# A graph layer's edge pipeline: turning, sums and zeroing moved to other ticks and another engine

### What is the reference?

```python
h = relu(layernorm(x))
agg = segment_sum(relu(h[src]), dst)
x = x + relu(relu((h + agg) @ W1 + b1) @ W2 + b2)          # layer 0
h = relu(layernorm(x))
Q, K, V = relu(h @ Wq + bq), h @ Wk + bk, h @ Wv + bv      # 8 heads of 8
hidden = V * hopwise[0]
for hop in range(3):
    if hop == 0:                                           # state M: 8 x 8 per head
        Kj = relu(K[row] + ef)
        M = segment_sum(norm * outer(Kj, V[row]), col)
    else:
        M = segment_sum(norm * M[row], col)
    H = einsum(Q, M); H = H / max(1, rms(H))
    hidden = hidden + hopwise[hop + 1] * H
x = x + hidden
```

### What was edited?

In the second half of the edge stage the turning of a group, and with it its copy, products and new rows, comes one tick earlier (the first group's turn stands at the end of its tick). The square of the new rows moves from the tick before their sums into the tick of the sums, and these sums go behind the other sums of the tick. `C0` and all that follows is two ticks earlier. The four state buffers are zeroed by ScalarE, ahead of its copy of the carry, where VectorE did it after its work on the slots.

```diff
-S0 = B0 + 4
-C0 = B0 + AU + 11
+S0 = B0 + 3
+C0 = B0 + AU + 9
...
-X1_STAT = {us[-1] + 9 + B0: us for us in X1_PAIRS}
+X1_STAT = {us[-1] + 7 + B0: us for us in X1_PAIRS}
...
# ScalarE
-                us = X1_STAT.get(g + 1)
+                us = X1_STAT.get(g)
                 if us is not None:
                     act.wait_ge(x1_e, us[-1] + 1)
                     pb, some = x1p[us[0] % R1E // 2], of_pair(us[0], us)
                     act.activation(pb[:, 1, some, :], pb[:, 0, some, :], ACT.Square).then_inc(squared2_e, 1)
...
+                if 0 < g - 4 - B0 < AU:
+                    copy_turned_edges(g - 4 - B0)
                 u = g - 5 - B0
-                if 0 <= u < AU:
-                    act.wait_ge(turned_e, u + 1)
-                    wait(act, mm1_e, u)
-                    act.activation(hT1e[:, :], pte[:, 0:W], ACT.Copy).then_inc(copied_e, 1)
-                u = g - 6 - B0
...
+                if g == B0 + 4:
+                    copy_turned_edges(0)
...
                 if g == D0 - 1:
+                    act.wait_ge(wn_set, len(NORMS))
+                    for b in range(4):
+                        act.activation(mg[b][:, :, :].rearrange("p k c -> p (k c)"), epsc[:, 0:1].to_broadcast([P, EH * MW]),
+                                       ACT.Copy, scale=0.0).then_inc(mg_zero, 1)
                     act.wait_ge(carried, 1)
                     act.activation(crow[:, :], pQz[:, :], ACT.Copy).then_inc(crow_set, 1)
...
# TensorE
-                u = g - 7 - B0
+                u = g - 6 - B0
                 if 0 <= u < AU:
                     ten.wait_ge(relued_e, u + 1)
...
-                u = g - 6 - B0
+                u = g - 5 - B0
                 if 0 <= u < AU:
                     ten.wait_ge(copied_e, u + 1)
...
+                if 0 < g - 4 - B0 < AU:
+                    turn_edges(g - 4 - B0)
...
+                if g == B0 + 4:
+                    turn_edges(0)
...
# VectorE
-                    if us is not None:
-                        some = of_pair(us[0], us)
-                        vec.wait_ge(squared2_e, X1_NO[us[0]] + 1)
-                        own.add(vec.tensor_reduce(q[:, 0:2, E2 + some.start:E2 + some.stop],
-                                                  x1p[us[0] % R1E // 2][:, :, some, :], AX.X, ALU.add))
                     if m2 is not None:
...
+                    if us is not None:
+                        some = of_pair(us[0], us)
+                        vec.wait_ge(squared2_e, X1_NO[us[0]] + 1)
+                        own.add(vec.tensor_reduce(q[:, 0:2, E2 + some.start:E2 + some.stop],
+                                                  x1p[us[0] % R1E // 2][:, :, some, :], AX.X, ALU.add))
                     own.sync()
...
-                u = g - 7 - B0
+                u = g - 6 - B0
                 if 0 <= u < AU:
                     vec.wait_ge(mm2_e, u + 1)
...
-                    for b in range(4):
-                        vec.memset(mg[b][:, :, :], 0.0).then_inc(mg_zero, 1)
```

More of the change, by code:

```diff
@@ L322, in out_bank @@
             return pvd if m < DE else bank[2]
-        LATE = len([t for t in DENSE_TICKS if t + 10 <= B0 + 7])
+        LATE = len([t for t in DENSE_TICKS if t + 10 <= B0 + 6])
         pte, pae, pbe = bank[4], bank[5], bank[7]
@@ L493, in _ @@
                     sync.dma_start(dense_rows(out, m), rd[m % 2][:, :, :]).then_inc(out_kept[m % 2], 16)
-                u = g - 8 - B0
+                u = g - 7 - B0
                 if 0 <= u < AU:
@@ L645, in normalise, with copy_turned_edges @@
                 return ins
+            def copy_turned_edges(u):
+                act.wait_ge(turned_e, u + 1)
+                wait(act, mm1_e, u)
+                act.activation(hT1e[:, :], pte[:, 0:W], ACT.Copy).then_inc(copied_e, 1)
             act.wait_ge(cleared, 1)
@@ L864, in rows_out, with turn_edges @@
                     ins.then_inc(done, 1)
+            def turn_edges(u):
+                e = u + AU
+                ten.wait_ge(normed_e, e + 1)
+                ten.wait_ge(s_set, u + 1)
+                if u == 0:
+                    ten.wait_ge(fixed, 64)
+                    ten.wait_ge(counted, CU)
+                wait(ten, copied_e, u)
+                for j in range(EH // 2):
+                    c = slice(j * P, (j + 1) * P)
+                    ten.matmul(pte[:, c], h0e[e % 4][:, 2 * j:2 * j + 2, :], ident[:, :], start=True, stop=False,
+                               skip_group_check=True)
+                    for k in range(2):
+                        t = 2 * j + k
+                        ins = ten.matmul(pte[k * D:(k + 1) * D, c], ag[:, u * EH + t, :],
+                                         sel[u % 2][:, t * P:(t + 1) * P], start=False, stop=(k == 1),
+                                         skip_group_check=True)
+                ins.then_inc(turned_e, 1)
             def head_sum(hop, m, r):
```

### Where does the old version spend its time?

How to read it: one execution, slowest core, us unless ns; L and a number is a source line. 1 busy time by engine, 2 the same in 40 slices (tenths; PEclk the granted TensorE clock), 3 DMA queues, 4 the chain that set the end, 5 groups by cost and what they waited for, 6 DMA issues and landing times. The chain is left out here.

```text
span 1664.4 us, 22235 instructions
## 1 busy us (share of the span) xinstructions
PE 1282.9 (77%) x5842; PEld 797.2 (48%) x5842; DVE 1411.9 (85%) x2657; ACT 1091.3 (66%) x2992; POOL 1191.9 (72%) x1185
## 2 busy tenths in 40 slices
PE   4888888889888477778827777785778889888673
PEld 3666666566666344455513233332333335555452
DVE  6888988899998479999989999994656678999994
ACT  4998998699999555555535555545777766555552
POOL 7777777777775177777637777766766776777776
PEclk8999999899999789988868999987999899888997
DMA  4455554476666379999957888884433465666660
GB/s 135 101 129 116 128 128 123 119 173 163 161 152 147 95 221 333 324 334 320 331 192 281 317 301 309 305 304 114 114 114 108 116 181 160 177 178 176 173 173 16
DMA packets 282083, 313.84 MB, mean 189 GB/s; under 512 B 169105, under 2 KB 198665, under 8 KB 269670
## 3 DMA queue, kind: packets, MB, share of 16 engines
q1 hardware_dynamic: 225030, 246.39, 48.0%
q0 software_dynamic: 56928, 66.04, 15.7%
HBM read 214.54 MB, written 161.32 MB: 226 GB/s over the span
## 5 line engine op out<-in xcount | busy, mean ns | idle before, releaser
L608 POOL DMA_INDIRECT state<-state_hop,slot_of_src x392 | 392.0, 1000 | 135.4 <-issue 112.6
L870 PE MATMUL bank<-product,ident 128*128 128x512 f32 (+1 forms) x800 | 383.8, 638 | 128.0 <-DVE product L1237 127.8
L795 ACT ACTIVATE bank<-state,norm 128x512 f32<-128x512 f32 x392 | 254.6, 681 | 163.8 <-DMA state<-state_hop,slot_of_src 131.0
L1237 DVE TENSOR_TENSOR product<-bank,queries 128x512 f32<-128x512 f32 x392 | 263.0, 691 | 104.5 <-ACT bank L795 99.7
L870 PEld LDWEIGHTS bank<-product,ident 128*128 128x128 f32 x800 | 161.2, 206 | 344.1 <-issue 186.5
L584 POOL DMA_INDIRECT row_of_src<-node_rows,pos_int x196 | 195.3, 996 | 103.6 <-issue 58.2
L570 POOL DMA_INDIRECT x_edges<-in_x,dst_tiles x196 | 205.9, 1051 | 59.9 <-issue 58.8
L570 POOL DMA_INDIRECT x_edges<-in_x,src_tiles x196 | 199.9, 1020 | 62.6 <-issue 56.7
L624 POOL DMA_INDIRECT out<-rows,dst_out x196 | 192.4, 982 | 67.8 <-issue 53.3
L1443 DVE SCALAR_TENSOR_TENSOR acc<-acc,same_as_before,bank 128x512 f32<-128x512 f32 x196 | 146.5, 748 | 10.9 <-ACT bank L795 10.3
L1231 DVE SCALAR_TENSOR_TENSOR acc<-acc,same_as_before,bank 128x512 f32<-128x512 f32 x196 | 148.0, 755 | 0.0
(11 more groups left out here) (224 smaller groups left out, 2858.3 us busy)
## 6 DMA issues: line engine op xcount, KB each, us to landing
state_hop<-acc SPq DMA_DIRECT2D x96, 1024.0 KB, 4.7
x_nodes<-in_x SPq DMA_DIRECT2D x49, 256.0 KB, 4.6
src_row<-in_src_row SPq DMA_DIRECT2D x49, 256.0 KB, 3.6
out<-out_rows SPq DMA_DIRECT2D x49, 256.0 KB
dst_row<-in_dst_row SPq DMA_DIRECT2D x49, 256.0 KB, 3.5
kv_rows<-kv SPq DMA_DIRECT2D x49, 256.0 KB
gg<-head_sums SPq DMA_DIRECT2D x98, 128.0 KB
kv_back<-kv_rows SPq DMA_DIRECT2D x49, 256.0 KB
```

What stands on the lines that cost most here:

```text
L608: pool.indirect_dma_start(out=mg[u % 4][:, k, :], out_offset=None, in_=d_m[hop - 1], in_offset=bass.IndirectOffsetOnAxis(ap=sidx[:, t:t + ...
L795: act.activation(pw[t % len(pw)][:, :], mg[u % 4][:, k, :], ACT.Copy, scale=wn12[:, t:t + 1]).then_inc(weighted, 1)
L870: ins = ten.matmul(ph[:, 0:k * D].rearrange("p (c j) -> p c j", j=HD), ident[:, :], part, start=(r == 0), stop=(r == HD - 1))
L1237: vec.tensor_tensor(ihj(pr[u // 2 % 2][:, u % 2 * EH + t % EH, :]), ihj(pw[t % len(pw)][:, :]), over_j(Q[:, t, :]), ALU.mult).then_inc(mul ...
```

### How long did it take before?

| | before |
|---|---|
| median of three runs | 1671.82 us (1668.5 to 1673.7) |
| profiled execution, time | 1666.23 us |
| its span | 1664.4 us |
| VectorE / TensorE / ScalarE / GpSimd busy, share of the span | 85% / 77% / 66% / 72% |
| ScalarE busy, 400 to 480 us | 75.40 of 80 us |
| ScalarE busy, 300 to 310 us | 3.47 of 10 us |
| ScalarE busy, 540 to 560 us | 16.45 of 20 us |

### Did it help?

The edit cost 0.52% of the run time.

| | before | after |
|---|---|---|
| median of 20 runs each | 1667.77 us (1661.75 to 1678.09) | 1676.40 us (1670.63 to 1683.97) |
| ratio to before, 95% interval | 1 | 1.0052 [1.0035, 1.0069] |
| span of the profiled execution | 1664.4 us | 1670.7 us |
| first turn of the second half (TensorE) | 300.92 | 301.39 |
| last new rows stored (SyncE) | 568.89 | 577.27 |

The change makes the kernel 0.52% slower. The forecast of no change was wrong, though 1676.4 us lies in its range. The last four lines of the table are marks in us, each from one profiled execution. By them the loss arises between the first turn and the last store: 267.97 us before, 275.88 us after, +7.9 us. From the first gather of the next stage to that of the hop it is 284.56 us before and 284.35 us after.

A forecast was written before the change was run, and what follows sets the result against it. The prediction took ScalarE as close to full in the second half of the edge stage, with only idle time to win or lose. Terms 4 - 5 + 1 + 0 gave 0 us: 1671 us, range 1662 to 1679.

The forecast's parts named there:

- The start: Start of the second 49 groups of edges: the turned copy may hold ScalarE longer, plus 1 us.
- The steady stretch: Some 22 tick pairs: ScalarE waits for VectorE's factors once the square moves, up to 9 us, 4 to 5 refilled: plus 4.
- The drain: End of the edges: two light ticks of 2 to 3 us fall away, ScalarE still does their work: minus 5 us.
- The zeroing: Carry's copy: ScalarE's zeroing delays it 0 to 2 us, VectorE's no longer stands beside the put: minus 1 to plus 1, taken as 0.

### Why the forecast of no change was wrong

**Main cause.** The change put idle time into the second half of the edge stage in two places, worth more than the shorter end gives back. In that stage all engines follow one list of ticks, and ScalarE is close to full (75.40 of 80 us busy). The larger part is the turning one tick earlier: with it and the zeroing on ScalarE, the first copy and the first compare moved so that they held no engine, and the square and sums in their old ticks, the output of the last dense tile (tick 102, counted from the first turn) came 8.6 us later and the ratio was 1.0029 [1.0012, 1.0046]. The smaller part is the square: with nothing but the square of the new rows moved into the tick of their sums, and these sums put last in it, the same output came 3.8 us later, and the ratio was 1.0037 [1.0020, 1.0055] (medians 1676.24 and 1670.96 us). In the whole change it came 12.4 us later, the sum of the two, the end gave back 4.5 us, and the ratio was 1.0052 [1.0035, 1.0069].

**The start: forecast plus 1 us, measured plus 5.7 us. This is the step that failed.** The forecast saw only ScalarE's copy of the first turned tile held longer. What counts is TensorE: one more product and one more turn stand ahead of the dense tile's product right after a 6 us wait. That product came 4.1 us later, and the output of tick 56, the first dense tile behind the first turn, 5.7 us later. Keeping VectorE and ScalarE from being held there changed none of it (+5.65 us at tick 56). With the chain moved a tick earlier only from group 24 or group 4 on, the extra step cost 3.5 us each time, and the start stayed at its old length. So about 3.5 us is the price of squeezing two steps into one tick.

The other 2.1 us go with the low clock and the gaps at the start: granted clock 0.55 in place of 0.68 over the first 12 us. The added product and turn took 3.55 us there at 0.50 (304.62 to 308.17 us), and the same instructions 1.91 us in the kernel before at 1.00 (313.09 to 315.00 us). With the gap of 0.48 us in front of them this makes 2.1 us, an estimate from these rows. A kernel with the same early turn but the square in its old tick, whose clock stayed at 0.50 until 325 us, lost 7.3 us by tick 56 instead of 5.7; up to there its instructions are those of the changed kernel. That the clock makes up all of the 2.1 us was not isolated.

**The steady stretch: forecast plus 4 us, measured plus 6.7 us from tick 56 to 102.** The forecast said that ScalarE's square of 0.63 us had filled the time in which VectorE makes the factors, and that about half of the loss is refilled. That was right in kind and size: ScalarE's wait for the factors rose from 2.7 to 10.0 us in 340 to 545 us, its wait for the turned tile fell from 5.5 to 2.6 us, and the square moved alone cost 3.8 us by tick 102. Not forecast is that the drain, from the last dense output to the last store, became 1.5 us longer by it. The forecast had no term for the other 2.9 us: the early turn alone lost them behind tick 56, in steps of 1.3 us at ticks 70 to 74 and 1.8 us at ticks 94 to 100. The two kernels that took the extra step at group 4 or 24 lost nothing lasting there. In the changed kernel the granted clock is 0.93 over the 76 us from 12 us after the first turn, against 0.98 before, with one stretch of 0.50 at 365 to 370 us; with the early turn alone it is 0.98. What makes these steps stays open.

**The drain: forecast minus 5 us, measured minus 4.5 us.** From the last dense output to the last store the time fell from 14.61 to 10.12 us. The size is right, but the forecast did not see that the shorter end is paid for at the start: a chain one tick earlier for its last group has one more step in an early tick. With the chain moved in the middle of the stage 3.5 us were paid and 2.2 us returned. The rest of the 4.5 us needs the sums two ticks earlier: with them back in their old ticks and the turning early, the drain was 2.2 us shorter.

**The zeroing: forecast 0, measured 0.** It took 7.32 us inside ScalarE's idle time; from the first gather of the outer products to the first of the hop it is 284.56 us before and 284.35 us after. It was not moved alone.

**The sum** of the forecast was 0; the profile has +5.7 at the start, +6.7 from tick 56 to 102 and -4.5 in the drain, or +7.9 us; the medians differ by 8.6 us. The forecast also read ScalarE as never standing still in the pair of ticks it looked at. The row of the root there shows 0.23 us idle, which changes no term.

### What carries over to other kernels?

Before moving a small operation between ticks, look at what stands right behind it: an activation of 0.6 us that filled the wait for another engine's reply was free there, and in the one other place tried it cost 3.8 us over 22 pairs of ticks. A chain made one tick shorter is not less work: its extra step is paid where the chain moves ahead, so price that tick on each engine, above all if it stands right behind a wait in which the engines have run dry. Date the ticks by an operation that kept its tick, counted from a common event. Two kernels that differed only in the first tick then agreed within 0.12 us over the whole stage, where the runs of one kernel scatter by several us. One profiled execution each is thin all the same: in one kernel a delay of 1.1 us appeared and was made up again.

### What did the runs show of the hardware?

- TensorE's granted clock behind the same 6 us wait depended on what followed. In three kernels that kept TensorE busy for all of the next 12 us it was 0.67 or 0.68 over them. In three with waits for ScalarE's copy between the products (10.49, 10.45 and 10.43 us busy) it was 0.55 or 0.56. In the two kernels that waited 3 us there it was 0.66 with 12.00 us busy and 0.54 with 10.25 us. In 5 us slices it was 0.64 at 305 to 310 us in the kernel before, and still 0.50 in the changed one.
- ScalarE zeroed 128x2048 f32 from a broadcast column in 1.83 us (7.32 us for four), close to VectorE's 1.76 us for one buffer, which with the 0.38 us between them came to 8.2 us for the four (850.43 to 858.61).
